# Column attention in f16 halves: Wfc moved from the attention output to v, the attention product split into f16 halves, both normalisations on GpSimd, and a new order of the engines' work

## The edit

The product with Wfc is taken before the attention product, on v: attn (v Wfc) instead of (attn v) Wfc.

- v is computed like q and k, with three passes of 512 columns and the weights stationary, leaves PSUM as f32 with bias and ReLU on ScalarE (`v32`), and is multiplied with f32 `wT` by four f32 passes of 128 columns into the same bank (`vf_ps`, now `fv`). `fv` is split: `fv_hi` on ScalarE, `fv_lo` on VectorE.
- The attention product takes f16 halves: `pT_hi` (ScalarE, both columns), `pT_lo` (VectorE, both columns), twelve passes of 256 columns instead of eight f32 ones. Its result `u_ps` is the convolved output; ScalarE puts bias and ReLU on it in place, VectorE adds it to x. `o_hi`, `o_lo` and the three passes of the last convolution are gone.
- Both columns' normalisations are on GpSimd; VectorE keeps the reciprocals.
- `q_hi` moves from ScalarE to VectorE; q and k halves have two buffers.
- New order on every engine: `xn` is made four pairs ahead, q, k, v two pairs ahead. TensorE: scores(i), transposes(i-1), v, k, q(i+2), fv(i+1), attention product(i-1).

The removed lines stand in the kernel above; cut here are also the preamble (weights' transposes and splits) and the loops' bounds.

```diff
...
+LEAD = 4
...
+        v32 = [sb(f"v32_{n}", [C, H, PAIR]) for n in range(2)]
+        fv_hi = [sb(f"fv_hi{n}", [128, PAIR * HALVES, C], F16) for n in range(2)]
+        fv_lo = [sb(f"fv_lo{n}", [128, PAIR * HALVES, C], F16) for n in range(2)]
...
+        q_ps, k_ps, vf_ps, u_ps = bank("q_ps"), bank("k_ps"), bank("vf_ps"), bank("u_ps")
...
+            def qkv_passes(m, n):
+                return [(wT_hi[:, m, :], x_hi[n][:, :, :]), (wT_lo[:, m, :], x_hi[n][:, :, :]),
+                        (wT_hi[:, m, :], x_lo[n][:, :, :])]
             def step(i, par):
...
                 if live(i):
...
+                    wait(pe, q_lo_done, i + 1)
                     wait(pe, k_lo_done, i + 1)
...
                     for w in range(PAIR):
                         wait(pe, exp_done[w], i)
                         for a in range(HALVES):
                             rows = slice(a * 128, (a + 1) * 128)
                             last = product(s_ps[w][:, a * H:(a + 1) * H],
...
+                                           [(q_hi[par][:, rows, w], k_hi[par][:, :, w]),
+                                            (q_hi[par][:, rows, w], k_lo[par][:, :, w]),
+                                            (q_lo[par][:, rows, w], k_hi[par][:, :, w])])
                         last.then_inc(s_in_psum[w], 1)
...
                 if live(i - 1):
                     for w in range(PAIR):
                         wait(pe, probs_done[w], i)
+                        wait(pe, pT_lo_done[w], i - 1)
                         for a in range(HALVES):
                             for b in range(HALVES):
                                 last = nc.tensor.transpose(t_ps[w][:, b * H + a * 128:b * H + (a + 1) * 128],
                                                            probs[nxt][w][:, a, b * 128:(b + 1) * 128], ident[:, :])
                         last.then_inc(t_in_psum[w], 1)
...
+                if live(i + 2):
+                    wait(pe, x_lo_done, i + 3)
...
+                    wait(pe, fv_lo_done, i + 1)
+                    product(v_hw, qkv_passes(2, par)).then_inc(v_in_psum, 1)
+                    wait(pe, k32_done, i + 2)
+                    product(k_hw, qkv_passes(1, par)).then_inc(k_in_psum, 1)
+                    wait(pe, q32_done, i + 2)
+                    product(q_hw, qkv_passes(0, par)).then_inc(q_in_psum, 1)
+                if live(i + 1):
+                    wait(pe, v32_done, min(i + 3, N) if isinstance(i, int) else i + 3)
+                    if not live(i + 2):
...
+                    for t in range(PAIR * HALVES):
+                        w, tok = t // HALVES, slice(t % HALVES * 128, (t % HALVES + 1) * 128)
+                        last = nc.tensor.matmul(vf_ps[:, t * C:(t + 1) * C], v32[nxt][:, tok, w], wT[:, 3, :],
+                                                start=True, stop=True)
+                    last.then_inc(fv_in_psum, 1)
                 if live(i - 1):
...
+                    wait(pe, fv_lo_done, i)
+                    wait(pe, res_done, i - 1)
+                    for w in range(PAIR):
+                        wait(pe, pT_lo_done[w], i)
+                        last = product(u_ps[:, w * H:(w + 1) * H],
+                                       [(values[nxt][:, w * HALVES + b, :], pT[w][:, b, :]) for b in range(HALVES)
+                                        for values, pT in ((fv_hi, pT_hi), (fv_lo, pT_hi), (fv_hi, pT_lo))])
+                    last.then_inc(u_in_psum, 1)
...
             def step(i, par):
                 nxt = 1 - par
+                if live(i):
+                    wait(act, fv_in_psum, i + 1)
+                    wait(act, u_in_psum, i - 1)
+                    nc.scalar.activation(fv_hi[par][:, :, :].rearrange("p t c -> p (t c)"), vf_ps[:, :],
+                                         ACT.Copy).then_inc(fv_hi_done, 1)
+                if live(i - 2):
+                    wait(act, u_in_psum, i - 1)
+                    nc.scalar.activation(u_ps[:, :], u_ps[:, :], ACT.Relu, bias=b_raw[:, 3:4]).then_inc(y_done, 1)
+                if live(i + 3):
+                    wait(act, xn_done, i + 4)
+                    wait(act, q_in_psum, i + 2)
+                    nc.scalar.activation(x_hi[nxt][:, :, :], xn[nxt][:, :, :], ACT.Copy).then_inc(x_hi_done, 1)
                 if live(i - 1):
...
+                    wait(act, u_in_psum, i - 1)
+                    for w in range(PAIR):
+                        wait(act, t_in_psum[w], i)
+                        nc.scalar.activation(pT_hi[w][:, :, :], t_ps[w][:, :].rearrange("p (b h) -> p b h", h=H),
+                                             ACT.Copy).then_inc(pT_hi_done[w], 1)
                 if live(i + 2):
...
+                    wait(act, v_in_psum, i + 3)
+                    wait(act, fv_in_psum, i + 1)
+                    nc.scalar.activation(v32[par][:, :, :], v_hw, ACT.Relu, bias=b_raw[:, 2:3]).then_inc(v32_done, 1)
+                if live(i):
+                    for w in range(PAIR):
+                        wait(act, max_done[w], i + 1)
+                        wait(act, t_in_psum[w], i - 1)
+                        wait(act, rsum_done[w], i)
+                        for a in range(HALVES):
+                            last = nc.scalar.activation(probs[par][w][:, a, :], s_ps[w][:, a * H:(a + 1) * H], ACT.Exp,
+                                                        bias=negmax[w][:, a:a + 1], accum_out=sums[w][:, a:a + 1])
+                        last.then_inc(exp_done[w], 1)
+                if live(i + 2):
+                    wait(act, k_in_psum, i + 3)
+                    wait(act, k_lo_done, i + 2)
+                    nc.scalar.activation(k32[:, :, :], k_hw, ACT.Relu, bias=b_raw[:, 1:2]).then_inc(k32_done, 1)
+                    wait(act, q_in_psum, i + 3)
+                    wait(act, q_lo_done, i + 2)
                     nc.scalar.activation(q32[:, :, :], q_hw, ACT.Relu, bias=bq_scaled[:, :],
                                          scale=SCALE).then_inc(q32_done, 1)
...
             def step(i, par):
                 nxt = 1 - par
...
                 if live(i + 2):
                     wait(pool, x_hi_done, i + 3)
                     nc.gpsimd.tensor_tensor(x_lo[par][:, :, :], xn[par][:, :, :], x_hi[par][:, :, :],
                                             ALU.subtract).then_inc(x_lo_done, 1)
                 if live(i + 1):
                     wait(pool, k_hi_done, i + 2)
...
+                    nc.gpsimd.tensor_tensor(k_lo[nxt][:, :, :], k32[:, :, :], k_hi[nxt][:, :, :],
+                                            ALU.subtract).then_inc(k_lo_done, 1)
                     wait(pool, q_hi_done, i + 2)
...
+                    nc.gpsimd.tensor_tensor(q_lo[nxt][:, :, :], q32[:, :, :], q_hi[nxt][:, :, :],
+                                            ALU.subtract).then_inc(q_lo_done, 1)
+                if live(i):
+                    for w in range(PAIR):
+                        wait(pool, rsum_done[w], i + 1)
+                        nc.gpsimd.tensor_tensor(
+                            probs[par][w][:, :, :], probs[par][w][:, :, :],
+                            rsum[w][:, :].rearrange("p (a o) -> p a o", o=1).to_broadcast([128, HALVES, H]),
+                            ALU.mult).then_inc(probs_done[w], 1)
...
+            def reciprocal_sum(i, w):
+                wait(dve, exp_done[w], i + 1)
+                wait(dve, probs_done[w], i)
+                nc.vector.reciprocal(rsum[w][:, :], sums[w][:, :]).then_inc(rsum_done[w], 1)
...
+                if live(i + 1):
+                    wait(dve, k32_done, i + 2)
+                    nc.vector.tensor_copy(k_hi[nxt][:, :, :], k32[:, :, :]).then_inc(k_hi_done, 1)
+                    wait(dve, q32_done, i + 2)
+                    nc.vector.tensor_copy(q_hi[nxt][:, :, :], q32[:, :, :]).then_inc(q_hi_done, 1)
+                if live(i):
+                    wait(dve, fv_hi_done, i + 1)
+                    nc.vector.tensor_tensor(fv_lo[par][:, :, :].rearrange("p t c -> p (t c)"), vf_ps[:, :],
+                                            fv_hi[par][:, :, :].rearrange("p t c -> p (t c)"),
+                                            ALU.subtract).then_inc(fv_lo_done, 1)
+                if live(i - 2):
+                    behind = static and p < 2
+                    col = (p - 2 + PAIRS if behind else p - 2) * PAIR
+                    place = Xhw[1 - buf if behind else buf][:, :, bass.ds(col, PAIR)]
+                    wait(dve, y_done, i - 1)
+                    nc.vector.tensor_tensor(place, place, u_hw, ALU.add).then_inc(res_done, 1)
+                if live(i):
+                    for w in range(PAIR):
                         wait(dve, s_in_psum[w], i + 1)
                         nc.vector.tensor_reduce(negmax[w][:, :], s_ps[w][:, :].rearrange("p (a g) -> p a g", g=H),
                                                 AX.X, ALU.max, negate=True).then_inc(max_done[w], 1)
...
                 if live(i - 1):
...
```

(113 more changed lines are left out.)

87 lines of the change are left out of this document (7 added, 80 removed).

## The computation

```python
# x: (16, 128, 256, 64) f32 = batch, channels C, rows H, columns W; weights 128x128 f32
def _conv1x1_relu(x, w, b):
    return relu(einsum('oc,bchw->bohw', w, x) + b[None, :, None, None])

def conv(rep):                                         # rep = _gn(x): group norm, 32 groups, eps 1e-5
    q = _conv1x1_relu(rep, wq, bq).transpose(0, 3, 2, 1)   # b w h c
    k = _conv1x1_relu(rep, wk, bk).transpose(0, 3, 2, 1)
    v = _conv1x1_relu(rep, wv, bv).transpose(0, 3, 2, 1)
    attn = softmax(einsum('bwhc,bwgc->bwhg', q, k) / sqrt(C), axis=-1)
    out = einsum('bwhg,bwgc->bwhc', attn, v).transpose(0, 3, 2, 1)
    return _conv1x1_relu(out, wfc, bfc)

result = x + conv(_gn(x))
```

## The kernel as it stood

| what | value |
|---|---|
| time, median of 3 runs | 3483.19 us (3481.63 to 3483.22) |
| the profiled execution, its own time | 3481.28 us |
| its span in the trace | 3479.5 us |
| busy: TensorE matmul (PE) | 3400.3 us, 98% |
| busy: TensorE weight load (PEld, overlaps PE) | 2584.7 us, 74% |
| busy: VectorE (DVE) | 3259.7 us, 94% |
| busy: ScalarE (ACT) | 3076.8 us, 88% |
| busy: GpSimd (POOL) | 2286.0 us, 66% |
| chain of waits that ended last | PE 89%, DVE 7%, issue 1%, ACT 1% |
| granted TensorE clock, mean | 0.996 |
| DMA | 269.33 MB, mean 77 GB/s |

### Its profile

How to read it: one execution, slowest core, us unless ns; L and a number is a source line. 1 busy time by engine, 2 the same in 40 slices (tenths; PEclk the granted TensorE clock), 3 DMA queues, 4 the chain that set the end, 5 groups by cost and what they waited for, 6 DMA issues and landing times.

```text
span 3479.5 us, 75733 instructions
## 1 busy us (share of the span) xinstructions
PE 3400.3 (98%) x25094; PEld 2584.7 (74%) x25094; DVE 3259.7 (94%) x6904; ACT 3076.8 (88%) x7682; POOL 2286.0 (66%) x2070
## 2 busy tenths in 40 slices
PE   5999999999999999999999999999999999999996
PEld 3777777777777777777777777777777777777775
DVE  7999999999999999989999999999999999999885
ACT  4999999899998999989999899998999989999996
POOL 3666666666666666666666666666666666666664
PEclk9999999999999999999999999999999999999998
DMA  4004040040400404013040210403004040040202
GB/s 196 0 0 193 0 178 15 0 193 0 193 0 31 162 0 193 0 70 123 0 193 0 113 81 0 193 0 155 39 0 193 0 193 0 23 170 0 97 0 97
DMA packets 38090, 269.33 MB, mean 77 GB/s; under 512 B 4737, under 2 KB 5250, under 8 KB 5250
## 3 DMA queue, kind: packets, MB, share of 16 engines
q1 hardware_dynamic: 38018, 268.72, 19.5%
HBM read 134.48 MB, written 134.22 MB: 77 GB/s over the span
## 4 chain that ended last, share of the span: by engine, by line
PE 89%; DVE 7%; issue 1%; ACT 1%; POOL 0%; SPq 0%; DMA 0%; DVEq 0%; POOLq 0%; ACTq 0%
PE o_ps L203 24%; PE s_ps L203 19%; PE vf_ps L203 18%; PE t_ps L246 11%; PE q_ps L203 9%; PE k_ps L203 8%; DVE negmax_w L448 1%; DVE o_lo L452 1%; DVE x_sample L487 1%; DVE probsT_w L467 1%; DVE probs_w L429 1%; DVE pieces L373 1%; DVE v L437 0%; ACT q L305 0%; ACT k L308 0%
## 5 line engine op out<-in xcount | busy, mean ns | idle before, releaser
L340 POOL TENSOR_TENSOR probs_w<-probs_w,rsum_w 128x512 f32<-128x512 f32 x512 | 533.1, 1041 | 715.0 <-DVE rsum_w L443 715.0
L203 PE MATMUL o_ps<-probsT_w,v 128*128 128x256 f32 x4096 | 977.6, 381 | 0.5 <-ACT probsT_w L311 0.5
L284 ACT ACTIVATE probs_w<-s_ps,negmax_w 128x256 f32<-128x256 f32 x2048 | 947.6, 493 | 0.0
L203 PEld LDWEIGHTS o_ps<-probsT_w,v 128*128 128x128 f32 x4096 | 735.5, 189 | 206.2 <-ACT probsT_w L311 117.1
L350 POOL TENSOR_TENSOR k_lo<-k,k_hi 128x512 f16<-128x512 f32 x512 | 593.4, 1159 | 414.4 <-DVE k_hi L464 414.4
L448 DVE TENSOR_REDUCE negmax_w<-s_ps 128x2 f32<-128x512 f32 x1024 | 673.3, 679 | 4.0 <-PE s_ps L203 4.0
L305 ACT ACTIVATE q<-q_ps,bq_scaled 128x512 f32<-128x512 f32 x512 | 352.4, 688 | 322.1 <-PE q_ps L203 322.1
L346 POOL TENSOR_TENSOR x_lo<-xn,x_hi 128x512 f16<-128x512 f32 x512 | 596.7, 1166 | 1.6 <-ACT x_hi L296 1.6
L352 POOL TENSOR_TENSOR q_lo<-q,q_hi 128x512 f16<-128x512 f32 x512 | 597.4, 1167 | 0.0
L203 PE MATMUL s_ps<-k_hi,q_hi 128*128 128x256 f16 x2048 | 563.2, 275 | 6.0 <-POOL q_lo L352 5.9
L246 PEld LDWEIGHTS t_ps<-ident,probs_w 128*128 128x128 f32 x4096 | 478.8, 141 | 113.6 <-POOL probs_w L340 13.6
(11 more groups left out here) (67 smaller groups left out, 6856.2 us busy)
## 6 DMA issues: line engine op xcount, KB each, us to landing
x_sample<-in_x SPq DMA_DIRECT2D x128, 1024.0 KB, 7.3
out_x<-x_sample SPq DMA_DIRECT2D x128, 1024.0 KB, 9.4
w_raw<-in_L_conv_wq SPq DMA_DIRECT2D x1, 64.0 KB
w_raw<-in_L_conv_wk SPq DMA_DIRECT2D x1, 64.0 KB
w_raw<-in_L_conv_wv SPq DMA_DIRECT2D x1, 64.0 KB
w_raw<-in_L_conv_wfc SPq DMA_DIRECT2D x1, 64.0 KB
b_raw<-in_L_conv_bq SPq DMA_DIRECT2D x1, 0.5 KB
b_raw<-in_L_conv_bk SPq DMA_DIRECT2D x1, 0.5 KB
```

The costliest lines, as they stand in the source:

```text
L203: last = nc.tensor.matmul(psum, stationary, moving, start=(n == 0), stop=(n == len(pairs) - 1))
L284: last = nc.scalar.activation(probs[par][w][:, a, :], s_ps[w][:, a * H:(a + 1) * H], ACT.Exp, bias=negmax[w][:, a:a + 1], accum_out=sums[w ...
L340: nc.gpsimd.tensor_tensor(probs[nxt][1][:, :, :], probs[nxt][1][:, :, :], rsum[1][:, :].rearrange("p (a o) -> p a o", o=1).to_broadcast([1 ...
```

## Expected

TensorE bounds the kernel before; after the change ScalarE does at 6.26 us a pair. 512 pairs make 3205 us, plus 114 us of ends 3319, plus 20 us for waits: 3340 us expected, between 3255 and 3440.

## Measured

Slower: a run takes 11.7% more time than it did.

The change made the kernel slower: 3890.3 us median (3889.44 to 3890.57), against 3482.41 us for the kernel before on the same chip, a ratio of 1.1171 with a 95% interval of 1.1152 to 1.1190.

The account below looks back on a forecast made before the run.

Parts of the forecast that it names:

- TensorE as the bound of the kernel before, 6.58 us a pair: Kernel before: TensorE busy 1635 of 1640 us at clock 1.00, a pair taking 6.58 us from one v to the next.
- the 114 us that the forecast set aside for the ends: Whole kernel: what 512 x 6.58 us leave of 3483 us, added to the 3205 us of 512 pairs after the change.
- TensorE after the change, forecast at 5.97 us a pair: TensorE's work per pair after the change: sum of 5.97 us, 0.61 us less than before.
- The fv product: TensorE: four f32 passes, half as many and half as wide as the old attention product's eight, estimated at 0.44 us.
- The other terms: TensorE per pair: scores 1.36 us, attention product as twelve f16 passes 1.36, q, k, v and transposes 2.81.
- ScalarE as the new bound, forecast at 6.26 us: ScalarE per pair: 5.94 us before, net +0.32 from copies lost and gained, so about 6.26 us and the bound.
- VectorE at about 5.9 us and GpSimd at about 5.5 us: Busy time per pair: VectorE from 6.29 to about 5.9 us, GpSimd from 4.42 to about 5.5 with one more normalisation.
- 20 us for waits: Whole kernel: 20 us added for waits between engines that are all nearly full.
- The way to the other side that the forecast named: Four engines over 85% stall each other, or GpSimd and VectorE slow each other: 0.4 us more a pair, about 3540 us.

## Review

### Why the prediction was wrong

The forecast was 3340 us, faster, by TensorE's saving; the kernel took 3890 us.

**The main cause.** VectorE's two f32-to-f16 copies of k and q, and GpSimd's instructions, hold each other up, and the change put them side by side on the path that sets the pace. A copy that had always taken 0.42 us took 0.91 us in the mean: nearly half of them still 0.42 us, most of the others 1.26 to 1.38 us, ending 0.28 to 0.29 us behind the GpSimd instruction that was running when they began. On the other side GpSimd's normalisation, 1.04 us before, took 1.27 us in the mean and up to 1.99. With only the form of the two copies changed (one source in PSUM, one in SBUF; 0.68 us each, never held; TensorE waits for them where it waited for their source) the changed kernel took 3474.79 us instead of 3890.3. A run with GpSimd's normalisations cut to an eighth of their columns and VectorE untouched took 3482.55 us and points the same way, but less sharply, since it also took 1.44 us of GpSimd's time out of a pair.

The Trainium skill says it in "SBUF — State Buffer", section "Who interferes with whom": GpSimd's path to SBUF is VectorE's second one, and a VectorE copy in its two-port mode and a GpSimd instruction exclude each other, the later one waiting for the earlier to end. The trace agrees: 1.26 against 0.42 us, both sides held in turn. The Trainium skill says in "VectorE: DVE Perf Modes", section "Why PSUM operands drop a tier", that a PSUM operand rules that mode out; the run with the PSUM source agrees, at 0.68 us. That new form also has two sources instead of one, and no run separates the two differences.

**TensorE as the bound of the kernel before, 6.58 us a pair.** Right: it was busy 1635 of 1640 us. The 6.58 us are those of an undisturbed pair; the mean is 6.64, so part of the 114 us that the forecast set aside for the ends are longer pairs. That changes nothing in the comparison.

**TensorE after the change, forecast at 5.97 us a pair.** Wrong by one term. The fv product was priced at 0.44 us, as half the number of the old attention product's passes at half their width. But the eight records of that old product (called eight passes in the text on the change) were four f32 products with two records each, and fv is four products too: eight records, 0.94 us. The other terms held: attention product 1.31 us (forecast 1.36), scores 1.36, q, k, v and transposes together 2.82 (forecast 2.81). TensorE's work became 6.43 us, 0.15 less than before and not 0.61: 77 us in all at best, where 312 were forecast. So even without the holding the forecast gain was not there, and the repaired form, with the PSUM source, gained 0.22% (0.12 to 0.32).

**ScalarE as the new bound, forecast at 6.26 us.** The size was nearly right: 1404.67 of 1640 us at 7.45 us a pair is 6.38. It was not the bound, since TensorE's 6.43 is above it.

**VectorE at about 5.9 us and GpSimd at about 5.5 us.** This step failed. They came to 6.84 and 6.10 us of busy time a pair. The sum of 5.9 comes out only with `q_hi` at the 421 ns of `k_hi` before, a price measured in a gap: GpSimd stood idle until `k_hi` was done (414.4 us of idle time with that releaser in the page of before). In the new order GpSimd normalises or makes `x_lo` at that moment, and 421 ns is not the price there, for either copy. GpSimd's added normalisation was likewise priced as if it ran alone, at 1.04 us.

**20 us for waits.** The forecast allowed 20 us in all, 0.04 us a pair, for waits between engines that are nearly full. This failed with the step before: in the changed kernel the matmuls of v waited 297.2 us for VectorE's `fv_lo` and 129.4 us for GpSimd's `x_lo`, and even the repaired form keeps 0.21 us a pair (6.64 us in the mean against 6.43 undisturbed).

**The ring.** VectorE's order put both copies between one reciprocal and the next `fv_lo` (the low half of fv, which empties the bank that the next v needs). Where both copies are held, the way fv_lo, v, exponentials, reciprocal, xn, copies, fv_lo takes 7.60 us, and the copies are 2.49 us of it. Where GpSimd's normalisation is the one that is held, `x_lo` stands behind it in GpSimd's order and v waits for `x_lo`. The order itself weighs less: with `fv_lo` put ahead of the copies, which were held nearly as much, the kernel took 3795.27 us, 95 us less.

**The way to the other side that the forecast named.** It named GpSimd and VectorE slowing each other down, at 3540 us, and gave slower a chance of 0.10. The direction was the right one; the size was put at 0.4 us a pair, for 6.7 us. The pair came to 7.45: the two copies together stood 0.98 us above their free time in the mean and the two normalisations 0.46 us.

Open: the repaired form has 6.43 us a pair by the starts of an undisturbed pair and 6.64 in the mean; TensorE's waits in it for `fv_lo` and `x_lo` (33.5 and 21.3 us of 1640, 0.22 us a pair) were seen, not taken away. It freed GpSimd of the copies as it freed the copies of GpSimd, so how the 416 us divide between the two sides is not shown.

### What to carry to other kernels

Before work is moved between VectorE and GpSimd, look in the timeline at what each is doing while the other's SBUF-to-SBUF instructions run: a duration measured while the other engine was idle is a floor, not a price. A group whose smallest and mean durations lie far apart (406 and 910 ns) may be held: see what runs beside its long ones. The median alone can hide it: with the normalisations cut to 32 columns `q_hi` had a median of 432 ns and a mean of 828. The sign was there before the change: `xn` took from 562 to 1361 ns, 706 in the mean. Giving VectorE's two copies a source in PSUM made each slower by itself (0.68 for 0.42 us) and the changed kernel 416 us quicker. And count the records of an f32 matmul against the instructions in the code before pricing a new one by them.

### What the runs showed of the hardware

- The holding goes both ways. In the changed kernel the copies reached 1390 ns (free 407) and GpSimd's normalisation 1987 ns (free 1038). With column 0 normalised by VectorE, the copies' median was 424 ns and GpSimd's normalisation of column 1 rose from 1041 to 1969 ns.
- Not only copies are held: `xn`, f32 from SBUF to SBUF, took 555 ns at the least and up to 1366 ns in the changed kernel.
- A product with a per-partition column, f32 in and f16 out, behaves as a copy does: 0.48 us free, 1.22 to 1.27 us in the mean beside GpSimd, and 4032.61 us for the kernel.
- VectorE instructions with a PSUM source were not held: in the kernel whose copies reached 1390 ns `fv_lo` took 671 to 699 ns, `pT_lo` 669 to 701, the maxima 665 to 700 and the residual 696 to 736.
- At a granted clock of 1.00 an f32 product of 128 columns is two records of about 0.117 us between starts (0.94 us for eight); one of 256 columns is two of 0.2175 us (1.74 us for eight).
